# Attention scores on 32-row strips, masks shared between two engines, and wide sums in the last stage

### Which function is being tuned?

```python
h = tok(x); h = concat([h, txt(x_txt)])                  # 64 x 142 x 128
a = layernorm(h)
for each of 16 heads (head size 32):
    xh = a @ Wl[h].T + bl[h]; Q, K, V = xh @ Wq[h], xh @ Wk[h], xh @ Wv[h]
    A = softmax(where(causal, -inf, Q @ K.T)); F[h] = A @ V
h = h + concat(F) @ Wo.T + bo
x = layernorm(h)
top_v, top_i = top_k(softmax(x @ gate_w.T), 4); top_v = softmax(top_v)
routed = sum over the 4 chosen of 16 experts: top_v * (gelu(x @ w1 + b1) @ w2 + b2)
shared = mean of 2 more experts
h = h + routed + shared
```

### What was edited?

In the attention the product of queries and keys runs over the 32 partitions of one head instead of 64 partitions with zeroed keys; `own_keys` goes. Head sets 0 and 1 keep the mask written by TensorE. For sets 2 and 3 VectorE adds the mask while it takes the maximum and writes masked, negated scores into SBUF, and ScalarE takes the exponentials from there. ScalarE also makes the last of the four copies of transposed probabilities. The tail's scores use four 32-column products per half instead of two of 64. In the expert part, the weight of a choice travels with its row (rows of 130 instead of 129 words) and is multiplied in where the routed output leaves PSUM; the last stage then only adds, in operations of 128x512, one of them on GpSimd. The bias rows and their weights span 128 partitions instead of 18, zeros below.

```diff
-ROW = D + 1
+ROW = D + 2
-        b2_rows = sb("b2_rows", [ALL_EXPERTS, D])
+        b2_rows = sb("b2_rows", [128, D])
...
         def st_fill(pe, u):
...
+                rows = slice(2 * HD * p, 2 * HD * p + 2 * HD)
                 for k in range(2):
-                    for a in range(2):
-                        last = nc.tensor.matmul(bank[6 + p][64 * a:64 * a + 64, k * SEQ:(k + 1) * SEQ],
-                                                q_tail[:, 2 * p + a, 2 * k:2 * k + 2, :],
-                                                qk[u][:, QUADS + 2 * p + a, :], start=False, stop=(k == 1))
+                    for g in range(QUADS):
+                        last = nc.tensor.matmul(bank[6 + p][BLOCK * g:BLOCK * g + BLOCK, k * SEQ:(k + 1) * SEQ],
+                                                q_tail[rows, g, 2 * p + k, :], qk[u][rows, QUADS + g, :],
+                                                start=False, stop=(k == 1))
...
         def s_fill(pe, u):
             for g in range(QUADS):
-                for k in range(2):
-                    rows = slice(64 * k, 64 * k + 64)
-                    last = nc.tensor.matmul(bank[2 * (g // 2) + k][:, (g % 2) * 2 * MAIN:(g % 2 + 1) * 2 * MAIN],
-                                            qk[u][rows, g, 0:MAIN], k_own[rows, g, :, :], start=False, stop=(g % 2 == 1))
-                    if g % 2:
-                        last.then_inc(s_mm[2 * (g // 2) + k], 1)
+                for r in range(SETS):
+                    rows = slice(HD * r, HD * r + HD)
+                    last = nc.tensor.matmul(bank[r][:, g * MAIN:(g + 1) * MAIN], qk[u][rows, g, 0:MAIN],
+                                            qk[u][rows, QUADS + g, 0:MAIN], start=(r >= PE_MASKED and g == 0),
+                                            stop=(g == QUADS - 1))
+                    if g == QUADS - 1:
+                        last.then_inc(s_mm[r], 1)
...
                     f_fill(2)
-                    mask_fill(pe, 2)
                     f_fill(3)
-                    mask_fill(pe, 3)
-                    pe.wait_ge(ko_ready, at(i, u, 2, 2 + 2))
-                    settle(pe)
                     s_fill(pe, w)
...
+                    def turn_copy(r):
+                        act.wait_ge(t_mm, at(i, u, SETS, r + 1))
+                        nc.scalar.copy(probsT[:, r, :, 0:MAIN], bank[r][:, :].rearrange("p (j s) -> p j s", j=OWN)).then_inc(ta_ev, 1)
...
                         tail_exps(p)
+                    turn_copy(3)
                     act.wait_ge(f_mm, at(i, u, 4, 4))
...
                 def maxes(r):
                     dve.wait_ge(s_mm[r], at(i, u, 1, 1))
-                    nc.vector.tensor_reduce(nmax[:, OWN * r:OWN * r + OWN], bank[r][:, :].rearrange("p (j s) -> p j s", j=OWN),
-                                            AX.X, ALU.max, negate=True).then_inc(max_done, 1)
+                    if r < PE_MASKED:
+                        nc.vector.tensor_reduce(nmax[:, OWN * r:OWN * r + OWN], bank[r][:, :].rearrange("p (j s) -> p j s", j=OWN),
+                                                AX.X, ALU.max, negate=True).then_inc(max_done, 1)
+                        return
+                    if not first:
+                        dve.wait_ge(t_mm, at(i, u, SETS, r + 1 - SETS))
+                    settle(dve)
+                    for j in range(OWN):
+                        n = OWN * r + j
+                        nc.vector.tensor_tensor_reduce(probs[r][:, j * MAIN:(j + 1) * MAIN], bank[r][:, j * MAIN:(j + 1) * MAIN],
+                                                       mask_main[:, 0, :], -1.0, 3.0e38, ALU.add, ALU.min,
+                                                       accum_out=nmax[:, n:n + 1]).then_inc(max_done, 1)
...
                 t_evac(2)
-                t_evac(3)
...
-                nc.vector.tensor_copy(y_row[r], bank[4 + r % 2][:, 0:D]).then_inc(r_ev, 1)
+                nc.vector.tensor_scalar(y_row[r], bank[4 + r % 2][:, 0:D], y_end[r][:, 1:2], None, ALU.mult).then_inc(r_ev, 1)
...
         def final_dve(dve):
...
+                nc.vector.tensor_tensor(z[:, 0:n, 0, :], z[:, 0:n, 0, :], z[:, 0:n, 1, :], ALU.add).then_inc(y_step, 1)
...
-                for k in range(TOPK):
-                    for t in group(j):
-                        ins = nc.vector.scalar_tensor_tensor(o, z_in[j % ZR][:, a, k, :], top_w[:, t, k:k + 1], base, ALU.mult, ALU.add)
+                nc.vector.tensor_tensor(o, z[:, 0:n, 0, :], bank[j % 2][:, 0:n * 128].rearrange("p (t d) -> p t d", t=n),
+                                        ALU.add).then_inc(y_step, 1)
+                dve.wait_ge(z_pair, j + 1)
+                nc.vector.tensor_tensor(o, o, z[:, 0:n, 2, :], ALU.add).then_inc(y_add, 1)
+
+        def final_pool(pool):
+            for j in range(CGROUPS):
...
+                nc.gpsimd.tensor_tensor(z[:, 0:n, 2, :], z[:, 0:n, 2, :], z[:, 0:n, 3, :], ALU.add).then_inc(z_pair, 1)
```

More of the change, by code:

```diff
@@ L147, in fold_loads @@
                 sp.dma_start(wqkv_sb[:, :, c, :], w.rearrange("h i d -> i h d")).then_inc(attnw_in, 16)
-            wo_sets = wo_sb.rearrange("p (c e a n) -> p c a e n", c=2, a=2, e=2)
-            wo_quads = Wo.rearrange("p (c a e n) -> p c a e n", c=2, a=2, e=2)
-            for c in range(2):
-                for a in range(2):
-                    sp.dma_start(wo_sets[:, c, a, :, :], wo_quads[:, c, a, :, :]).then_inc(attnw_in, 16)
+            wo_sets = wo_sb.rearrange("p (r j d) -> p r j d", r=SETS, j=OWN)
+            wo_quads = Wo.rearrange("p (j r d) -> p r j d", r=SETS, j=OWN)
+            for r in range(SETS):
+                sp.dma_start(wo_sets[:, r, :, :], wo_quads[:, r, :, :]).then_inc(attnw_in, 16)
             sp.dma_start(bl_raw, bl).then_inc(attnw_in, 16)
@@ L158, in fold_loads @@
                          se_b1.rearrange("e (f p) -> (e f) p", p=128)).then_inc(ffnb_in, 16)
+            sp.wait_ge(b2_zero, 1)
             sp.dma_start(b2_rows[0:EXPERTS, :], re_b2).then_inc(ffnb_in, 16)
@@ L180, in setup_pool @@
             pool.wait_ge(zero_rows, 3)
+            nc.gpsimd.memset(b2_rows[:, :], 0.0).then_inc(b2_zero, 1)
         POOL_CONST = 6
+        b2_zero = sem("b2_zero")
         W_BANKS = -(-PATCH_STEPS // 4)
@@ L223, in fold_pe @@
                     if c == 2:
-                        g, q = 2 * (g // 2) + q // 2, 2 * (g % 2) + q % 2
+                        g, q = q, g
                     last = nc.tensor.matmul(bank[5][32 * q:32 * q + 32, c * QUADS + g:c * QUADS + g + 1],
@@ L717, in build @@
         SETS, OWN = 4, 4
+        PE_MASKED = 2
         xs = carve(2 * (MAIN + BLOCK)).rearrange("p (u s) -> p u s", u=2)
@@ L742, in build @@
         qk_mm, qk_ev, v_mm, v_ev = sem("qk_mm"), sem("qk_ev"), sem("v_mm"), sem("v_ev")
-        xs_ready, qt_ready, ko_ready, vo_ready = sem("xs_ready"), sem("qt_ready"), sem("ko_ready"), sem("vo_ready")
+        xs_ready, qt_ready, vo_ready = sem("xs_ready"), sem("qt_ready"), sem("vo_ready")
         s_mm = [sem(f"s_mm{r}") for r in range(SETS)]
-        max_done, exp_done, t_mm, t_ev, f_mm, norm_done = (sem(n) for n in (
-            "max_done", "exp_done", "t_mm", "t_ev", "f_mm", "norm_done"))
+        max_done, exp_done, t_mm, t_ev, ta_ev, f_mm, norm_done = (sem(n) for n in (
+            "max_done", "exp_done", "t_mm", "t_ev", "ta_ev", "f_mm", "norm_done"))
         st_mm, maxt_done, expt_done, normt_done, tt_mm, tt_ev, tb_ev = (sem(n) for n in (
@@ L750, in build @@
         rinv_done, rinvt_done, norm3_done = sem("rinv_done"), sem("rinvt_done"), sem("norm3_done")
+        MAXES = PE_MASKED + OWN * (SETS - PE_MASKED)
         def at(i, u, per, c):
@@ L756, in head_of @@
         def head_of(r, j):
-            return QH * (2 * (r // 2) + j // 2) + 2 * (r % 2) + j % 2
+            return SETS * j + r
         def attn_masks_pool(pool):
@@ L837, in attn_pe @@
             st_fill(pe, 0)
-            for r in range(SETS):
+            for r in range(PE_MASKED):
                 mask_fill(pe, r)
-            pe.wait_ge(ko_ready, 2)
-            settle(pe)
             s_fill(pe, 0)
@@ L870, in f_fill @@
                     def f_fill(r):
-                        pe.wait_ge(t_ev, at(i, u, SETS, r + 1))
+                        if r < 3:
+                            pe.wait_ge(t_ev, at(i, u, 3, r + 1))
+                        else:
+                            pe.wait_ge(ta_ev, at(i, u, 1, r - 2))
                         settle(pe)
@@ L924, in attn_pe @@
                     tt_fill(pe)
-        PADS = 6
+        PADS = 5
         def attn_pool(pool):
@@ L935, in spread @@
                                         head_rows[:, :].unsqueeze(1).unsqueeze(3).to_broadcast([128, QUADS, QH, TAIL]), ALU.mult).then_inc(qt_ready, 1)
[L937 to L940, removed]
             def own_values():
@@ L965, in attn_pool @@
             pool.wait_ge(dve_const, SETUP_ROWS)
-            nc.gpsimd.tensor_tensor(parity, head_rows[:, 0:2], head_rows[:, 2:4], ALU.add).then_inc(pad_ready, 1)
```

(89 more changed lines are left out.)

20 lines of the change are left out of this document (6 added, 14 removed).

### Where does the old version spend its time?

How to read it: one execution, slowest core, us unless ns; L and a number is a source line. 1 busy time by engine, 2 the same in 40 slices (tenths; PEclk the granted TensorE clock), 3 DMA queues, 4 the chain that set the end, 5 groups by cost and what they waited for, 6 DMA issues and landing times.

```text
span 2505.3 us, 60929 instructions
## 1 busy us (share of the span) xinstructions
PE 2264.7 (90%) x17693; PEld 1865.3 (74%) x17693; DVE 1401.9 (56%) x3872; ACT 1237.1 (49%) x4595; POOL 1446.7 (58%) x2104
## 2 busy tenths in 40 slices
PE   4889999999999999999993488777799999999998
PEld 3777767777777777777782366666699999999966
DVE  6767256666666666666417522222455555555557
ACT  2555245656666666666420254444355555555500
POOL 6877356666666666666620377777555555555500
PEclk7999889999999999999965699999899999999955
DMA  7989640000000000000100011111122222222265
GB/s 161 185 175 175 289 151 0 0 0 0 0 0 0 0 0 0 0 0 0 33 1 0 21 53 51 53 53 51 55 66 68 67 67 67 67 67 67 63 202 174
DMA packets 150361, 155.40 MB, mean 62 GB/s; under 512 B 26529, under 2 KB 126685, under 8 KB 147997
## 3 DMA queue, kind: packets, MB, share of 16 engines
q1 hardware_dynamic: 131254, 116.26, 18.1%
q0 software_dynamic: 19072, 38.72, 4.9%
HBM read 91.47 MB, written 63.43 MB: 62 GB/s over the span
## 4 chain that ended last, share of the span: by engine, by line
PE 73%; POOL 10%; issue 8%; DVE 6%; DMA 2%; ACT 1%; DVEq 0%; SPq 0%; POOLq 0%; ACTq 0%
PE bank L1495 12%; PE bank L1514 11%; POOL slot_rows L1442 8%; PE bank L778 6%; PE bank L860 5%; PE bank L811 5%; PE bank L573 5%; PE bank L875 4%; PE bank L798 3%; PE bank L804 3%; PE bank L920 2%; PE bank L867 2%; PE bank L783 2%; PE bank L1610 2%; PE bank L1608 2%
## 5 line engine op out<-in xcount | busy, mean ns | idle before, releaser
L1571 POOL DMA_INDIRECT routed_rows<-xT x300 | 332.2, 1107 | 268.6 <-DVE xT L1558 180.7
L1524 ACT ACTIVATE xT<-bank,xT 128x128 f32<-128x128 f32 x1200 | 342.4, 369 | 267.8 <-PE bank L1495 267.8
L1034 ACT ACTIVATE work<-bank,work 128x128 f32<-128x128 f32 x1024 | 360.0, 387 | 88.5 <-DVE work L1083 88.5
L956 POOL TENSOR_SCALAR work<-work 128x128 f32<-128x128 f32 x768 | 271.2, 372 | 226.0 <-DVE work L1088 222.5
L1442 POOL DMA_INDIRECT slot_rows<-work x288 | 276.4, 960 | 203.3 <-DVE work L1427 124.8
L1535 DVE COPY xT<-region 128x1028 f32 x302 | 211.3, 700 | 247.1 <-issue 150.0
L1495 PE MATMUL bank<-xT 128*128 128x128 f32 x2408 | 336.4, 283 | 0.0
L1514 PE MATMUL bank<-xT 128*128 128x128 f32 x2400 | 317.7, 275 | 0.0
L1495 PEld LDWEIGHTS bank<-xT 128*128 128x128 f32 x2408 | 293.4, 192 | 15.7 <-DVE xT L1541 2.1
L1514 PEld LDWEIGHTS bank<-xT 128*128 128x128 f32 x2400 | 292.9, 192 | 0.0
L1096 DVE COPY region<-bank 128x512 f32<-128x512 f32 x256 | 177.1, 692 | 145.3 <-PE bank L860 145.3
(11 more groups left out here) (246 smaller groups left out, 4406.5 us busy)
## 6 DMA issues: line engine op xcount, KB each, us to landing
region<-in_x_dram SPq DMA_DIRECT2D x192, 196.0 KB
slot_rows<-region SPq DMA_DIRECT2D x16, 1225.5 KB, 20.9
xT<-slot_rows SPq DMA_DIRECT2D x302, 64.5 KB, 1.8
xT<-routed_rows SPq DMA_DIRECT2D x17, 1024.0 KB, 5.6
region<-in_L_ffn_re_w_dram SPq DMA_DIRECT2D x32, 256.0 KB, 5.5
routed_rows<-xT POOLq DMA_INDIRECT x300, 2.3
slot_rows<-work POOLq DMA_INDIRECT x288, 2.3
out_dram<-xT SPq DMA_DIRECT2D x17, 256.0 KB, 2.5
```

Of the source, the lines that this page charges most:

```text
L956: nc.gpsimd.tensor_scalar(p, p, rinv[:, n:n + 1], 0.0, ALU.mult, ALU.add).then_inc(norm_done, 1)
L1034: nc.scalar.activation(probs[r][:, j * MAIN:(j + 1) * MAIN], bank[r][:, j * MAIN:(j + 1) * MAIN], ACT.Exp, bias=nmax[:, n:n + 1], accum_ou ...
L1524: nc.scalar.activation(act_r[u % 2][:, k, :], bank[2 + u % 2][:, k * 128:(k + 1) * 128], ACT.Gelu, bias=tile_w[u % 3][:, 2 * HIDDEN + k:2 ...
L1571: nc.gpsimd.indirect_dma_start(routed_rows, bass.IndirectOffsetOnAxis(ap=y_to[u], axis=0), y_row[u], None).then_inc(y_sent[u], 16)
```

### How long did it take before?

| What | Value |
|---|---|
| median of 3 runs (lowest to highest) | 2510.45 us (2506.39 to 2513.03) |
| profiled execution, time and span | 2507.1 us, span 2505.3 us |
| mean granted TensorE clock, whole span | 0.916 |
| busy over the span: PE / DVE / ACT / POOL | 90% / 56% / 49% / 58% |
| attention and norms, 470 to 1300 us | PE busy 821.61 of 830 us, clock 0.98 |
| one turn of the attention loop (1011.44 to 1025.45 us) | PE 13.91, DVE 9.28, ACT 8.69, POOL 9.31 us busy |
| last stage, 2390 to 2506 us | PE busy 108.93, DVE 80.61, ACT 9.08, POOL 0 us; clock 0.50; 188 GB/s |

### What happened to the run time?

Change in run time: -2.6%.

The kernel after the change takes 2444.41 us (median; 2437.73 to 2447.09) against 2509.43 us for the kernel before on the same chip: 0.9736 of it, 95% interval 0.9713 to 0.9760, so 65 us less.

A forecast was written before the change was run, and what follows sets the result against it. The prediction took TensorE to bound the attention loop and DMA to decide the last stage after the change. Its sum was 2510 + 6 (attention) - 40 (last stage) = 2476 us, range 2435 to 2520.

The forecast's parts named there:

- The clock of the last stage rises: Last stage: 128 rows raise the clock from 0.50; groups take 4.2 us instead of 6.4, 40 us less.
- TensorE bounds the attention loop: Attention loop: TensorE's sum is the 14.01 us turn; score products drop from 1.93 us, saving 0.5 to 0.8 us.
- The masked maxima cost 0.35 us each: Attention loop, VectorE: eight masked maxima take 2.8 us, 1.5 more than before; 0.3 to 0.5 us come through.
- VectorE is the only engine against which the savings stand: Attention loop: only VectorE's work ahead of the stream transpose offsets TensorE's savings; net about +0.1 us a turn.
- The two mask products fill the wait for the last transposed copy: Attention loop: two dropped mask products of 0.32 us count only 0.3 us, as they fill a wait.
- The routed stage keeps its time: Routed experts: no change in time, so no term in the sum.

### Why was the prediction right?

**The measured outcome.** The kernel became 65 us faster (2509.4 to 2444.4 us), and the main cause is the TensorE clock of the last stage, raised by the bias product that now spans 128 partitions. Four kernels give the last stage for each combination of that product and the sums: 125.8 us with 18 rows and narrow sums (the kernel before), 124.4 us with 18 rows and wide sums, 95.1 us with 128 rows and narrow sums, 78.5 us with both (the kernel after). With 18 rows the stage sits at clock 0.50 with TensorE busy throughout, whatever VectorE does. The rows alone, put into the kernel before, took 26 us off the whole kernel (2481.9 against 2508.0 us); taken back out of the kernel after, the kernel went to 2497.7 us. The wide sums are worth 1.4 us without the clock and 16.6 us with it, since with narrow sums VectorE then paces the stage at 4.56 us per group. What limits a group in the kernel after is the transfer: 3.50 us from group to group on average, with the DMA engines full at 363 to 387 GB/s.

**The forecast.** It said 2476 us within 2435 to 2520 us and faster; the time lies in the range and is 32 us below the forecast. By the traces 7 us of that come from the last stage, 17 us from the attention loop and 7.5 us from the routed stage, whose change is not shown to have to do with the edit. The forecast of the last stage was right in its mechanism; that of the attention loop was not, and the width of the range covered it. Its steps:

- *The clock of the last stage rises, because half its products used 18 rows while the routed stage's used 128: 40 us less.* Right in mechanism, and 47.3 us in the profiled execution. The term was mis-sized by the transfer rate: it took 322 GB/s, the highest five-microsecond window it had read, and 4.2 us per group (it also counted a group's 1024 and 256 KB as 1.25 million bytes where they are 1.31 million); the stage moved 363 to 387 GB/s, 3.50 us from group to group.
- *TensorE bounds the attention loop, and the score products fall from 1.93 us to 1.1 to 1.4 us.* Right: 1.10 us.
- *The masked maxima cost 0.35 us each, 1.5 us a turn more than two reductions, and what comes through loses what the score products saved: +6 us over 64 turns.* This step failed, in size and sign. A masked maximum takes 0.21 us, eight of them 1.7 us, 0.5 us more than the two reductions they replace. The stream transpose that stands behind them starts 5.7 us after the score products' start, as it did before, and the tail product that needs it starts 6.25 us after them instead of 6.67; the forecast had it 0.3 to 0.5 us later. The masked maxima do cost this product 0.40 us (with all masks on TensorE it starts at 5.85 us), but that comes off the 0.82 us that the score products saved and is not added to the old 6.67. The loop gained 0.17 us a turn, 10.7 us in all.
- *VectorE is the only engine against which the savings stand.* ScalarE, which the forecast priced only for its copy, is the next limit. In the kernel before, its 16 exponentials and the copy behind them ended 8.58 us after the score products' start, and TensorE, at work without a wait, reached the tail's scores, which need that copy, at 8.82 us. In the kernel after, the copy ends at 8.51 us and the tail's scores start 8.65 or 8.74 us after the score products (turns alternate), so that only 0.08 to 0.17 us of the 0.82 are left there. Half of the exponentials now read masked scores from SBUF and start 0.385 us apart instead of 0.342, 8 x 0.043 = 0.34 us more of ScalarE in each turn.
- *The two mask products fill the wait for the last transposed copy, so only 0.3 of their 0.64 us count.* Only 0.09 us count: from the start of the products of the last head set but one to the next scores it takes 1.48 us instead of 1.57, with a gap of 0.65 us and no mask product in it. A second wait that the forecast did not have takes the rest. VectorE's scaling of the last head set's probabilities now meets a 1.04 us GpSimd operation and ends 0.54 us after it, 1.41 us instead of 0.69, and the tail's maxima, its exponentials and ScalarE's copy queue behind. Before, GpSimd's zeroing of keys (`own_keys`) stood at this point of the turn and pushed that operation to a later one. With the long GpSimd operation cut into four, the scaling fell to 0.80 us (median), the turn by 0.38 us, and the kernel from 2444.4 to 2421.5 us.
- *The routed stage keeps its time.* It was 7.5 us shorter in the trace (594.1 to 586.6 us). That is not shown to be the change's doing: of three more kernels with the same routed code two took 586.6 and 586.9 us and one 594.7 us, and the kernel before with only the bias rows changed took 593.6 us. The difference is spread over the stage (4370 records of products in 500 us where it is short, 4316 to 4327 where it is long). What sets the one or the other is open.

So of some 1.4 us of TensorE time taken out of each attention turn (0.8 of scores, 0.6 of masks) 0.17 us arrived. Of the 0.82 us saved by the score products, 0.42 are left at the tail product, behind VectorE's masked maxima; 0.08 to 0.17 at the tail's scores, behind ScalarE's exponentials; and none at the last product of the turn, behind ScalarE's copy, where TensorE starts 13.47 us after the score products instead of 13.31. The mask product that stood behind that last one is gone (0.32 us), which leaves the turn 0.16 us shorter. Two single steps were tried: the GpSimd operation cut in four gave back 0.38 us a turn, with 0.31 to 0.39 us of the wait for ScalarE's copy left, and all masks back on TensorE gave 0.17 us in one run. There ScalarE's first copy ended 0.25 us earlier and the tail's scores started 0.25 us earlier, so the cost of masking on VectorE showed through ScalarE's exponentials and not through the maxima; this is read from the trace and was not tested by itself.

The Trainium skill bears on VectorE's scaling and GpSimd: "SBUF — State Buffer", section "SBUF: two separate sides", calls the port pair that the two share an exclusive lock, held for the whole instruction by whichever starts first, a VectorE operation with two inputs in SBUF or a GpSimd one. By that rule, the trace agrees: in attention GpSimd came first by 0.17 us, and VectorE's operation took 1.41 us instead of 0.69; in the last stage VectorE came first by 0.04 us, and GpSimd's 128x512 addition took 1.78 us, against 1.26 us for one under which VectorE was idle (in the kernel with the bias product on 18 rows). On the clock, the Trainium skill, "TensorE: Matmul & The Clock Gate", section "What's actually happening", says that the gate opens with how busy TensorE has been. By that sentence alone the last stage of the kernel before would have run at 2.4 GHz, since its TensorE was busy for 80.00 of the 80 us from 2400 to 2480; it had 0.50, so here the measurement decides: being busy was not enough, and rows of zeros made the difference.

### What carries over to other kernels?

Where a stage shows TensorE busy throughout at clock 0.50, look at how many rows its products use; padding the narrow products with zero rows cost no TensorE time here and took the stage from 125.8 to 95.1 us, and only then did shorter sums on the other engines pay. In that stage narrow products took turns with as many of 128 rows; in the attention turn of the kernel after, products of 32 and 64 rows stand among those of 128 and the clock is 1.00, and how many narrow products a stage may hold was not measured. Work taken off TensorE arrives only as far as the chains through the other engines are shorter than TensorE's: for each product that needs another engine's result, compare when that result is ready with when TensorE gets there, for every engine and not only for the one that gets more work. And look at what an operation that goes away had kept apart: where a VectorE operation with two inputs in SBUF and a GpSimd operation fall together, the later one waits for about what is left of the earlier.

### What was unexpected of the hardware?

- Products on 128x128 and 18x128 tiles in turn, back to back, kept the clock at 0.50 to the end of the stage, in two kernels; with 128x128 in both places its mean was 0.70 to 0.84 with narrow sums, where it went back and forth between 0.50 and 1.00, and 0.91 to 1.00 in the middle of the stage with wide sums. In all of them the clock had fallen at the start of the stage, where TensorE had little to do (0.66 us busy of 2380 to 2385 in the kernel before). With 128 rows it came back (in the kernel after 0.50 from 2367 to 2372 us, 0.82 from 2372 to 2377 and 1.00 from 2377 to 2382), with 18 rows it did not; whether the narrow products would also pull down a clock of 1.00 is not shown.
- The multiplication by zeros is free: at clock 0.50 a pair of records is 0.79 us on 18 rows and 0.80 us on 128 rows, and at clock 1.00 the bias product on 128 rows is 0.39 us.
- Where VectorE and GpSimd met on SBUF, the later operation lost 0.13 to 0.15 us less than what was left of the earlier: 0.72 us of 0.87 (VectorE behind GpSimd, attention), 0.52 of 0.65 (GpSimd behind VectorE, last stage), 0.49 of 0.62 (GpSimd's `own_keys` behind VectorE's scaling in the kernel before), 0.45 of 0.59 (a short GpSimd operation behind the scaling, with the long one cut in four).
- Parts that no change touched differ between executions: the time to the first score product was between 336.8 and 348.8 us over the six profiled kernels, and the routed stage took either about 587 or about 594 us.
